# First cross attention of a decoder kernel: scores as 64-row matmuls, a new order of the work in a tile, and one pair of maxima in eight copied by ScalarE

## The chip, the cores and the metric

The kernel runs on one core of a Trainium2 chip. The core has TensorE (matmuls, results into PSUM), VectorE, ScalarE and GpSimd for elementwise work, and SyncE, whose queue (SP) issues most DMAs. The metric is the device time of one execution in microseconds (us). PE is TensorE in the rows, PEld its weight loads, DVE is VectorE, ACT is ScalarE, POOL is GpSimd.

## The reference, cut to what matters

A decoder of two layers; each has an attention part, a cross attention to 6404 context rows, and a mixture of experts. The change is in the cross attention of the first layer, with 1024 tokens, 8 heads of 16 features and no mask:

```python
    def _L0_xattn_ref(x, y, Wq, bq, Wk, bk, Wv, bv, Wo, bo):
        ...
        q = x @ Wq + bq
        k = y @ Wk + bk
        v = y @ Wv + bv
        ...
        weight = jnp.einsum('bhqd,bhkd->bhqk', q, k) * scale
        weight = jax.nn.softmax(weight, axis=-1)
        out = jnp.einsum('bhqk,bhkd->bhqd', weight, v)
        out = out.transpose(0, 2, 1, 3).reshape(B, SQ, D_EMBED)
        return out @ Wo + bo
```

## The kernel before, in words

`xattn0_stage` works in four units; unit u takes four heads (the first four in units 0 and 1, the last four in 2 and 3) and one half of the tokens (512). Queries and keys are float32 numbers split into bf16 parts. For a head the parts lie under one another on 128 rows (partitions): six groups of 16 query rows in `qs` (`QS_ROWS`) meet seven groups of 16 key rows in `ks` (`K_ROWS`), and a last group (`M_ROW0`, row 112) has ones in the keys and the negative row maximum, in three bf16 parts, in the queries. One matmul over 128 rows so gives score minus maximum. `qm` is a second copy of some query parts for the odd heads, on rows 64 to 127, for the maxima.

A unit goes through 51 tiles of 128 keys (`TILES0`). For a tile TensorE makes the scores of four heads (L1283, four matmuls 128x512 into the four banks of `psE`, in two groups of two heads, `scores(u, t, g)`), ScalarE their exponentials, two activations of 1024 columns (`weights`, L1223), and TensorE the weighing with the values (L1296, float32, eight matmul instructions on 32 columns each into `psO`, `weigh`). The code issues the scores of tile t + 1 ahead of the weighing of tile t. Scores of a group wait until the exponentials of that group's last scores are done; the weighing waits for both exponentials.

The maxima of a unit must be there before its first scores. They are made from an approximation with 64 rows: a "pair" is two heads, one on rows 0 to 63 and one on rows 64 to 127, 128 queries against a chunk of 496 keys (L1265, `maximum`), into two banks. A unit has 104 pairs (13 chunks of keys x 2 pairs of heads x 4 groups of queries). Those of unit 0 and the first 12 of unit 1 run ahead of the first tile; the others stand between the tiles of the unit before. There a pair takes two of the three banks `psM` in turn, and VectorE reduces each bank with one tensor_reduce (L1406, `take`). What uses these banks has an entry number; an entry waits for the first of the two reductions of the entry before:

```python
e.wait_ge(max_done, max(2 * entry - 1, 0))
```

`kinds_in_tile` gives each tile two uses of the banks, three in some (tiles 12, 24 and 36 in unit 0; 6, 14, 28, 36 and 41 in units 1 and 2). Some are not pairs: "place" (the maxima transposed, to be put into the query rows), "sums" and "output" (the end of the unit before). On TensorE a tile with two uses runs: scores 0, scores 1, use 1, weighing, use 2. A tile with three: scores 0, use 1, scores 1, use 2, weighing, use 3. The engines are in step by semaphores, and each runs its own list in the order written. In unit 2 the pairs run out after tile 44; unit 3 has none.

When a unit's last pair is reduced, VectorE takes the maximum over the chunks and splits it into bf16 parts (`give_maxima`), TensorE transposes it, ScalarE copies it into `mrow`, and SP places it with three DMAs. VectorE also does four folds of maxima in unit 0 (`fold_lead`) and four reciprocals at the start of each later unit (`invert`, L1482).

SP loads keys in blocks: a block is eight DMAs (seven groups of rows and the ones). In the opening stage it loads the first block of keys and the near queries (6 DMAs); ScalarE's queue issues the three DMAs for `qm`.

Of the kernel before, what the change touches and what calls it, by code (L numbers as in the profile page):

```python
# [16 lines left out]
P = 128  # L17
# [83 lines left out]
QM_PARTS = (0, 1, 0)  # L101


def load_far_queries(engine, k, d, u, loaded):
# [3 lines left out]
    for b, part in enumerate(QM_PARTS):  # L108
        r = 64 + 16 * b
        src = rows[:, part, :].rearrange("(h two f) n -> two f h n", f=16, two=2)[1]  # L110
        engine.dma_start(k.qm[r:r + 16, u, :, :], src).then_inc(loaded, 16)


def load_near_queries(engine, k, d, u, loaded):

    hg, cols = u // 2, slice(HALF * (u % 2), HALF * (u % 2) + HALF)
    rows = d.q0_dram[64 * hg:64 * hg + 64, :, cols]
    for r, part in QS_ROWS:
        engine.dma_start(k.qs[r:r + 16, u, :, :], rows[:, part, :].rearrange("(h f) n -> f h n", f=16))\
            .then_inc(loaded, 16)  # L120


def load_queries(engine, k, d, u, loaded):

    load_far_queries(engine, k, d, u, loaded)
    load_near_queries(engine, k, d, u, loaded)


def load_key_rows(sp, d, out, heads, cols, r, part, loaded):

    src = d.k0_dram[:, part, cols].rearrange("(h f) n -> f h n", f=16)
    sp.dma_start(out[r:r + 16], src[:, heads, :]).then_inc(loaded, 16)


def load_key_ones(sp, d, out, cols, loaded):

    sp.dma_start(out[M_ROW0:P], d.key_ones[:, cols].unsqueeze(1).to_broadcast([P - M_ROW0, 4, cols.stop - cols.start]))\
        .then_inc(loaded, 16)
# [21 lines left out]
def opening_stage(nc, k, d):  # L160

    with ExitStack() as ctx:
# [99 lines left out]
        with nc.Block() as block:  # L262
            @block.sync
            def _(sp):
# [18 lines left out]
                for rows in (k.qs[80:96, :, :, :], k.qs[112:P, :, :, :]):  # L283
                    sp.dma_start(rows.rearrange("p a b n -> p (a b n)"), d.x0_zeros).then_inc(zeroed, 16)
                sp.dma_start(k.qm[112:P, :, :, :].rearrange("p a b n -> p (a b n)"), d.x0_zeros[:, 0:8 * HALF])\
                    .then_inc(zeroed, 16)
# [6 lines left out]
                near, first_keys = slice(0, 4), slice(0, FIRST_KEYS)  # L293
# [31 lines left out]
                load_near_queries(sp, k, d, 0, k.q_first)  # L325
# [8 lines left out]
                sp.wait_ge(zeroed, 48)  # L334
# [77 lines left out]
            def _(e):  # L412
# [141 lines left out]
                load_far_queries(e, k, d, 0, k.q_first)  # L554
# [447 lines left out]
def xattn0_stage(nc, k, d):  # L1002
# [5 lines left out]
    with ExitStack() as ctx:  # L1008
# [4 lines left out]
        ks = sb("keys", [P, H0, KVP], BF16)  # L1013
        qs, qm = k.qs, k.qm
# [8 lines left out]
        maxima = sb("maxima", [P, 4, 4, CHUNKS0 + 1])  # L1023
        mneg, mres = sb("mneg", [P, 16]), sb("mres", [P, 16])
        mpart = sb("mpart", [P, 3, 16], BF16)
        mpf = sb("mpf", [P, 3, 16])
# [16 lines left out]
        psM = [ps(f"M{i}", [P, 512]) for i in range(3)]  # L1043
# [8 lines left out]
        def key_chunk(head, c):  # L1052

            return (k.ks0 if c < 4 and head < 4 else ks)[:, head, CHUNK0 * c:CHUNK0 * c + CHUNK0]

        def key_tile(head, t):

            return (k.ks0 if t < FIRST_KEYS // P and head < 4 else ks)[:, head, P * t:P * t + P]
# [3 lines left out]
        max_mm, max_done = sem("max_mm"), sem("max_done")  # L1062
        m_ready, m_tr, m_row, m_placed = sem("m_ready"), sem("m_tr"), sem("m_row"), sem("m_placed")
# [34 lines left out]
        in_tile = {}  # L1098
        entry, pair = EARLY + LEAD - COPIED_LEAD + 1, PAIRS + LEAD
        for u in range(UNITS):  # L1100
            for t in range(TILES0):
                for kind in kinds_in_tile(u, t):
                    if kind == "max" and pair == UNITS * PAIRS:
                        continue
                    in_tile.setdefault((u, t), []).append((kind, entry, pair // PAIRS, pair % PAIRS))
                    entry, pair = entry + 1, pair + (kind == "max")
        LAST_ENTRY = entry

# [4 lines left out]
        with nc.Block() as block:  # L1113
            @block.sync
            def _(sp):
                def load_keys(heads, cols, loaded):
                    for r, part in K_ROWS:
                        load_key_rows(sp, d, ks[:, heads, cols], heads, cols, r, part, loaded)
                    load_key_ones(sp, d, ks[:, heads, cols], cols, loaded)

                near, far = slice(0, 4), slice(4, 8)
# [5 lines left out]
                for u in range(1, UNITS):  # L1127
                    load_queries(sp, k, d, u, q_stack)
                for dst, src in ((wo[:], d.x0_wo), (sum_rows[:], d.sum_rows)):
                    sp.dma_start(dst, src).then_inc(load, 16)  # L1130
                def load_far_piece(n):

                    b, piece = n // (len(K_ROWS) + 1), n % (len(K_ROWS) + 1)
                    cols, loaded = FAR_BLOCKS[b], far_keys_in[b]
                    if piece < len(K_ROWS):
                        load_key_rows(sp, d, ks[:, far, cols], far, cols, *K_ROWS[piece], loaded)
                    else:
                        load_key_ones(sp, d, ks[:, far, cols], cols, loaded)

                for u in range(UNITS):  # L1140
# [3 lines left out]
                    for part in range(3):  # L1144
                        r = M_ROW0 + part
                        sp.dma_start(qs[r:r + 1, u, :, :],
                                     mrow[16 * part:16 * part + 16, :]).then_inc(m_placed, 16)
# [3 lines left out]
                    for t in range(0, TILES0, 2):  # L1151
# [8 lines left out]
                        if 2 <= g < 2 + 4 * (len(K_ROWS) + 1):  # L1160
# [23 lines left out]
            def _(e):  # L1184
                def put_maxima_in_rows(u, entry):
                    e.wait_ge(m_tr, u + 1)
                    if u:
                        e.wait_ge(m_placed, 48 * u)
# [27 lines left out]
                def weights(u, t, g):  # L1216
                    n = TILES0 * u + t
                    e.wait_ge(scored, 2 * n + (g + 1))
# [19 lines left out]
                for u in range(UNITS):  # L1238
                    for t in range(TILES0):
                        weights(u, t, 0)  # L1240
# [14 lines left out]
            def _(e):  # L1255
                T = nc.tensor
                e.wait_ge(k.q_first, 16 * (len(QM_PARTS) + len(QS_ROWS)))

                def maximum(u, pair, banks, done):

                    c, h, qt = pair_place(pair)
                    for j in range(2):
                        r = slice(64 * j, 64 * j + 64)
                        q = qm[r, u, h, P * qt:P * qt + P] if j else qs[r, u, 2 * h, P * qt:P * qt + P]
                        T.matmul(banks[j], q, key_chunk(4 * (u // 2) + 2 * h + j, c)[r, :],  # L1265
                                 start=True, stop=True).then_inc(done, 1)

                def free_banks(entry):

                    e.wait_ge(max_done, max(2 * entry - 1, 0))  # L1270
                    return psM[2 * entry % 3], psM[(2 * entry + 1) % 3]

                def next_maximum(u, pair, entry):
                    if u == 2 and pair % 8 == 0:
                        e.wait_ge(far_keys_in[(CHUNK0 * (pair // 8 + 1) - 1) // (KVP // 4)], 16 * (len(K_ROWS) + 1))
                    maximum(u, pair, [bank[:, 0:CHUNK0] for bank in free_banks(entry)], max_mm)

                def scores(u, t, g):
# [22 lines left out]
                def place_maxima(u, entry):  # L1301
                    e.wait_ge(m_ready, u + 1)
                    T.transpose(free_banks(entry)[0][0:48, 0:P], mpf[:].rearrange("p a b -> p (a b)"), ident[:])\
# [1976 lines left out]
```

## Time and profile before

| what | value |
|---|---|
| median of 3 runs | 2707.45 us (2706.44 to 2709.51) |
| span of the profiled execution | 2706.5 us |
| PE busy | 2391.5 us, 88% |
| DVE busy | 2051.9 us, 76% |
| ACT busy | 1528.1 us, 56% |
| mean granted TensorE clock | 0.929 |

The page gives no time of the profiled execution other than its span, from the first to the last instruction. Busy shares are over the whole kernel; the stage in question lies at about 341 to 970 us. The granted clock is 1.00 at 2.4 GHz and 0.50 at 1.2 GHz.

### The profile page before, as it was taken

The page shows a single profiled execution, that of the slowest core. Times are in us where ns is not written, and L with a number is a line of the kernel's source. Part 1 is how long each engine was busy: PE and PEld are TensorE (multiplying, and loading weights), DVE is VectorE, ACT ScalarE, POOL GpSimd, SP SyncE. Part 2 cuts the span into 40 slices and gives each one's busy share as a digit, 9 for nine tenths or more (in the row PEclk, how much of TensorE's full clock was granted, in tenths as well). Part 3 has the DMA queues.
Part 4 walks back from the last instruction along what each step waited for, and adds up shares of the span by engine and source line. Part 5 has one row for each costly group of instructions (what it writes and reads, how often), then busy time and mean ns, then how long its engine had stood idle before and what let it go on. Part 6 is the DMA issues. An engine that isn't in the chain of part 4 may idle for free. (4 is left out here: it accounts for less than half of the span.)

```text
span 2706.5 us, 33877 instructions
## 1 busy us (share of the span) xinstructions
PE 2391.5 (88%) x10276; PEld 872.1 (32%) x10276; DVE 2051.9 (76%) x3028; ACT 1528.1 (56%) x1858; POOL 302.4 (11%) x333
## 2 busy tenths in 40 slices
PE   6888677999999979998466599999999999997998
PEld 3555411222222224444122133323333333332443
DVE  5676698999995224344797888989999998976775
ACT  5555496777768843333443566666666666653111
POOL 5665500000000000000164100000000000000000
PEclk8898957999999989999698599999999999998998
DMA  5454471220001159954003331122113111111100
GB/s 142 134 166 140 132 109 35 62 66 27 26 24 29 31 111 215 212 152 117 17 0 65 77 96 30 29 64 71 30 30 105 30 30 29 31 36 69 47 0 8
DMA packets 198858, 191.06 MB, mean 71 GB/s; under 512 B 18288, under 2 KB 159125, under 8 KB 197905
## 3 DMA queue, kind: packets, MB, share of 16 engines
q1 hardware_dynamic: 198573, 189.13, 27.0%
q8 instruction: 82, 1.34, 0.2%
q14 instruction: 59, 0.48, 0.1%
q10 hardware_dynamic: 144, 0.10, 0.0%
HBM read 144.28 MB, written 41.42 MB: 69 GB/s over the span
## 5 line engine op out<-in xcount | busy, mean ns | idle before, releaser
L2802 DVE TENSOR_TENSOR y_acc<-y_acc,y_probs 128x1024 f32<-128x1024 f32 x400 | 486.8, 1217 | 35.1 <-ACT y_probs L2490 23.3
L2490 ACT ACTIVATE y_probs<-y_E,y_mask_bias 128x1024 f32<-128x1024 f32 x408 | 433.1, 1111 | 72.0 <-PE y_E L2582 63.9
L1223 ACT ACTIVATE x_probs<-x_E 128x1024 f32<-128x1024 f32 x408 | 396.6, 1022 | 136.2 <-PE x_E L1283 134.2
L1406 DVE TENSOR_REDUCE x_maxima<-x_M 128x1 f32<-128x496 f32 x660 | 410.5, 669 | 27.4 <-PE x_M L1265 17.1
L2591 PE MATMUL y_O<-y_probs,y_values 128*64 128x512 f32 x1632 | 400.1, 611 | 0.0
L2581 PE MATMUL y_E<-y_qa,y_ks 128*128 128x512 f16 x816 | 313.4, 384 | 1.5 <-ACT y_copied L2463 1.2
L2582 PE MATMUL y_E<-y_qb,y_ks 66*128 66x512 f16 x816 | 311.6, 382 | 0.0
L2463 ACT ACTIVATE y_copied<-y_M 128x1024 bf16<-128x1024 f32 (+1 forms) x164 | 162.4, 990 | 213.1 <-PE y_M L2545 213.1
L2740 DVE TENSOR_REDUCE y_maxima<-y_M 128x2 f32<-128x1024 f32 (+2 forms) x195 | 231.2, 1186 | 41.2 <-PE y_M L2545 31.4
L1874 DVE TENSOR_TENSOR f_hidden<-f_act_out,f_spread 128x512 f32<-128x512 f32 x160 | 110.7, 693 | 174.2 <-ACT f_act_out L1705 143.2
L1296 PE MATMUL x_O<-x_probs,x_values 128*32 128x512 f32 x1632 | 218.1, 606 | 0.4 <-ACT x_probs L1223 0.4
L1705 ACT ACTIVATE f_act_out<-f_b 128x512 f32<-128x512 f32 x160 | 95.4, 597 | 186.4 <-PE f_b L1764 184.2
L1283 PE MATMUL x_E<-qs,x_keys 128*128 128x512 bf16 x688 | 185.1, 382 | 4.1 <-ACT x_probs L1223 2.4
L1764 PE MATMUL f_b<-f_xnT,f_weights 128*128 128x512 f32 x320 | 167.7, 606 | 5.1 <-DMA f_weights<-f_w_in 4.8
L2545 PE MATMUL y_M<-y_ks,y_qa 64*128 64x512 f16 (+1 forms) x742 | 146.0, 390 | 27.3 <-DVE y_maxima L2740 22.4
L1769 PE MATMUL f_b<-f_hidden,f_weights 128*128 128x512 f32 x320 | 163.3, 593 | 0.0
L2591 PEld LDWEIGHTS y_O<-y_probs,y_values 128*64 128x64 f32 x1632 | 100.0, 137 | 167.3 <-issue 153.2
L2751 DVE TENSOR_TENSOR y_running<-y_running,y_copied 128x1024 bf16<-128x1024 bf16 x192 | 127.4, 664 | 9.3 <-ACT y_copied L2463 9.0
L1265 PE MATMUL x_M<-x_keys,qs 64*128 64x496 bf16 x298 | 116.8, 392 | 16.4 <-DVE x_maxima L1406 16.4
L2581 PEld LDWEIGHTS y_E<-y_qa,y_ks 128*128 128x128 f16 x816 | 80.0, 98 | 138.5 <-issue 42.4
L2999 PE MATMUL g_b<-g_w_in,g_xnT 128*128 128x512 f32 x256 | 117.4, 604 | 5.5 <-DVE g_gate L3069 4.0
L2545 PEld LDWEIGHTS y_M<-y_ks,y_qa 64*128 64x128 f16 x742 | 35.8, 93 | 262.8 <-DVE y_maxima L2740 165.4
(503 smaller groups left out, 3159.1 us busy)
## 6 DMA issues: line engine op xcount, KB each, us to landing
f_spread<-comb_dram SPq DMA_DIRECT2D x160, 256.0 KB, 5.9
y_values<-v_dram SPq DMA_DIRECT2D x208, 128.0 KB, 2.2
v_dram<-a_v_out SPq DMA_DIRECT2D x26, 512.0 KB, 2.6
k_dram<-a_k_parts SPq DMA_DIRECT2D x26, 512.0 KB, 3.3
x_values<-v_dram SPq DMA_DIRECT2D x100, 128.0 KB, 2.2
f_weights<-f_w_in SPq DMA_DIRECT2D x40, 256.0 KB, 8.8
y_ks<-k_dram SPq DMA_DIRECT2D x75, 128.0 KB, 2.8
v_dram<-a_v_out SPq DMA_DIRECT2D x26, 256.0 KB, 2.1
```

The costliest lines, as they stand in the source:

```text
L1223: nc.scalar.activation(probs[:, n % 2, 2 * g:2 * g + 2, :], psE[:, 2 * g:2 * g + 2, :], ACT.Exp).then_inc(exped, 1)
L1283: ins = T.matmul(psE[:, j, :], key_tile(4 * (u // 2) + j, t), qs[:, u, j, :], start=True, stop=True)
L1296: ins = T.matmul(psO[32 * j:32 * j + 32, :], values[:, i, 32 * j:32 * j + 32], probs[:, n % 2, j, :], start=(t == 0), stop=(t == TILES0 - ...
L1406: V.tensor_reduce(maxima[:, 2 * h + j, qt, c:c + 1], psM[(2 * entry + j) % 3][:, 0:CHUNK0], AX.X, ALU.max).then_inc(max_done, 1)
L1764: T.matmul(gate_ps[i % ITEM_SLOTS][:], weights[:, pair, 0:P], xnT[:, HALF * h:HALF * h + HALF], start=True, stop=True).then_inc(gate_mm, 1)
L2490: A(probs[:, i, :], psE[:, 2 * (i % 2):2 * (i % 2) + 2, :].rearrange("p a b -> p (a b)"), ACT.Exp, bias=mask_bias[:, bass.ds(c * TILES_IN_ ...
L2545: ins = T.matmul(out[:, j, 0:width(c)], qa[r, u, j, q0:q0 + P], ks1[r, u // 2 % 2, c * 512 + KVP * j:c * 512 + KVP * j + width(c)], start= ...
L2581: T.matmul(psE[:, 2 * slot + j, :], ks1[:, u // 2 % 2, keys], qa[:, u, j, :], start=True, stop=False)
L2582: ins = T.matmul(psE[:, 2 * slot + j, :], ks2[:, u // 2 % 2, keys], qb[:, u, j, :], start=False, stop=True)
L2591: ins = T.matmul(psO[u % 2][DH1 * j:DH1 * j + DH1, :], values[:, i, DH1 * j:DH1 * j + DH1], probs[:, i, 512 * j:512 * j + 512], start=Fals ...
L2740: V.tensor_reduce(maxima[:, u % 2, :, 2 * g, bass.ds(c, 1)], scores[:, :, 0:width(c)], AX.X, ALU.max)\
L2802: ins = V.tensor_tensor(acc[:, u % 2, :], acc[:, u % 2, :], probs[:, i, :], ALU.add)
```

## The change

- Each head now has 64 rows, twice: rows 0 to 63 of the old stack become "low" 0 and rows 64 to 127 "low" 1 (`row_place`). The even head of a pair lies on partitions 0 to 63, the odd one on 64 to 127. `qm` goes; the maxima use low 0 for both heads.
- The scores of two heads are four matmuls of 64 rows (two heads x two lows, the second accumulated onto the first) in place of two of 128. The shape of the results and the exponentials are the same.
- The order of a tile on TensorE is now scores 0, use 1, scores 1, use 2, weighing, use 3 if there is one.
- A pair with number 3 modulo 8 that stands between tiles is "spare": 37 pairs, 11 for unit 1 and 13 for each of units 2 and 3. ScalarE copies its two banks to SBUF as bf16 (one activation of 992 columns, or two of 496 where the banks are the third and the first), VectorE merges the copy into `spare_max` with a tensor_tensor max (not for the first of each unit), and at the unit's end reduces `spare_max` and copies the result into `maxima` (`take_spares`). An entry that follows a spare waits for the whole copy and for all the reductions before it. The spare itself waits as a pair does.
- By position in the tile, 19 spares are the first use (4 of them with two copies) and 18 the second (7 with two copies). ScalarE makes the copy of a second use after the first exponential of the next tile, that of a first use after the second exponential of the tile.
- A key block is 16 DMAs (one for each of two heads) in place of eight, queries of a unit 12 in place of nine, six of them for unit 0 on ScalarE's queue. The maxima are placed with two DMAs of three rows in place of three of one.

```diff
+LOW_ROWS = 64
+def row_place(r, head):
+    return r // LOW_ROWS, LOW_ROWS * head + r % LOW_ROWS
...
+                    if kind == "max" and pair % 8 == SPARE_PAIR:
+                        kind = "spare"
+                        spare_number[entry] = len(spare_number)
...
+                def copy_spare(entry):
+                    n = spare_number[entry]
+                    e.wait_ge(spare_mm, 2 * n + 2)
+                    if first_spare(n):
+                        if n:
+                            e.wait_ge(spare_taken, spare_unit(n) - 1)
+                        out = spare_max[:]
+                    else:
+                        e.wait_ge(spare_merged, merged_before(max(n - 1, 0)))
+                        out = spare[:, n % 2, :, :]
+                    banks = spare_banks(entry)
+                    heads = 2 // len(banks)
+                    for b, scores in enumerate(banks):
+                        ins = nc.scalar.activation(out[:, b:b + heads, :], scores[:, :, 0:CHUNK0], ACT.Copy)
+                    ins.then_inc(spare_copied, 1)
...
                         weights(u, t, 0)
+                        for kind, entry, _, _ in before[1:2]:
+                            if kind == "spare":
+                                copy_spare(entry)
                         if u and t == 0:
                             copy_output(u - 1)
                         weights(u, t, 1)
+                        for kind, entry, _, _ in before[2:]:
+                            if kind == "spare":
+                                copy_spare(entry)
+                        for kind, entry, _, _ in in_tile.get((u, t), ())[0:1]:
+                            if kind == "spare":
+                                copy_spare(entry)
...
                 def free_banks(entry):
 
-                    e.wait_ge(max_done, max(2 * entry - 1, 0))
+                    for before in (entry - 2, entry - 1):
+                        if before in spare_number:
+                            e.wait_ge(spare_copied, spare_number[before] + 1)
+                    e.wait_ge(max_done, max(taken_before[entry] - ((entry - 1) not in spare_number), 0))
...
-                    for j in (2 * g, 2 * g + 1):
-                        ins = T.matmul(psE[:, j, :], key_tile(4 * (u // 2) + j, t), qs[:, u, j, :],
-                                       start=True, stop=True)
-                    ins.then_inc(scored, 1)
+                    for low in range(2):
+                        for j in range(2):
+                            r = slice(64 * j, 64 * j + 64)
+                            ins = T.matmul(psE[:, 2 * g + j, :], key_tile(2 * (u // 2) + g, low, t)[r, :], qs[r, u, low, g, :],
+                                           start=(low == 0), stop=(low == 1))
+                            if low:
+                                ins.then_inc(scored, 1)
...
-                                e.wait_ge(m_placed, 48 * (nu + 1))
-                            scores(nu, nt, 0)
-                            if len(uses) == 3:
-                                use_banks(u, *uses.pop(0))
-                            scores(nu, nt, 1)
-                        if len(uses) == 2:
-                            use_banks(u, *uses.pop(0))
+                                e.wait_ge(m_placed, 32 * (nu + 1))
+                            for g in range(2):
+                                scores(nu, nt, g)
+                                if uses:
+                                    use_banks(u, *uses.pop(0))
                         weigh(u, t)
-                        if uses:
-                            use_banks(u, *uses.pop(0))
+                        for use in uses:
+                            use_banks(u, *use)
...
+                def merge_spare(n):
+                    if first_spare(n):
+                        return
+                    e.wait_ge(spare_copied, n + 1)
+                    e.wait_ge(spare_merged, merged_before(n))
+                    V.tensor_tensor(spare_max[:], spare_max[:], spare[:, n % 2, :, :], ALU.max).then_inc(spare_merged, 1)
...
+                def take_spares(u, entry):
+                    merge_spares_until(entry)
+                    e.wait_ge(spare_merged, merged_before(spares_through(u)))
+                    V.tensor_reduce(spare_top[:], spare_max[:], AX.X, ALU.max).then_inc(spare_taken, 1)
```

## Rows read from the trace of the kernel before

**Rows 1.** The page, costliest groups: count | busy us, mean ns | idle before, releaser.
```profile
L1223 ACT ACTIVATE x_probs<-x_E 128x1024 f32<-128x1024 f32 x408 | 396.6, 1022 | 136.2 <-PE x_E L1283 134.2
L1406 DVE TENSOR_REDUCE x_maxima<-x_M 128x1 f32<-128x496 f32 x660 | 410.5, 669 | 27.4 <-PE x_M L1265 17.1
```

**Rows 2.** Busy time by stretch: length, each engine, PEclk, DMA share, GB/s.
```profile
341.00:426.00 85.00, 61.16 (x225) 11.76 (x225) 80.34 (x142) 79.29 (x88) 0.28 (x1) 0.50 0.60 82
575.00:615.00 40.00, 37.29 (x225) 9.15 (x222) 36.31 (x59) 28.16 (x30) 0.00 (x0) 1.00 0.27 70
615.00:718.60 103.60, 99.69 (x610) 25.67 (x609) 98.14 (x163) 72.50 (x76) 1.26 (x1) 1.00 0.09 25
```

**Rows 3.** Timeline of one tile, TensorE: start us, length us, engine, line, operation.
```profile
601.06 1.04 PE L1283 MATMUL x_E<-qs,ks 128*128 128x512 bf16 x4
602.03 0.38 PE L1265 MATMUL x_M<-x_keys,qs 64*128 64x496 bf16 x1
...
602.34 1.07 PE L1296 MATMUL x_O<-x_probs,x_values 128*32 128x512 f32 x8
...
603.34 0.38 PE L1265 MATMUL x_M<-x_keys,qs 64*128 64x496 bf16 x1
...
603.66 1.04 PE L1283 MATMUL x_E<-qs,ks 128*128 128x512 bf16 x4
```

**Rows 4.** Timeline of a tile with three uses, TensorE and VectorE.
```profile
504.42 0.38 PE L1265 MATMUL x_M<-x_keys,qs 64*128 64x496 bf16 x1 [0.23 <-DVE x_maxima L1406]
...
504.73 0.60 PE L1283 MATMUL x_E<-qs,x_keys 128*128 128x512 bf16 x2
505.58 0.38 PE L1265 MATMUL x_M<-x_keys,qs 64*128 64x496 bf16 x1 [0.24 <-DVE x_maxima L1406]
...
505.89 1.06 PE L1296 MATMUL x_O<-x_probs,x_values 128*32 128x512 f32 x8
...
504.27 1.25 DVE L1406 TENSOR_REDUCE x_maxima<-x_M 128x1 f32<-128x496 f32 x2
```

**Rows 5.** Timeline of VectorE, the first reduction after the pair at 602.03.
```profile
602.45 0.68 DVE L1406 TENSOR_REDUCE x_maxima<-x_M 128x1 f32<-128x496 f32 x1
```

**Rows 6.** Timeline of a tile of unit 3, which has no pairs.
```profile
880.83 3.91 ACT L1223 ACTIVATE x_probs<-x_E 128x1024 f32<-128x1024 f32 x4 [0.27 <-PE x_E L1283]
...
881.16 1.06 PE L1296 MATMUL x_O<-x_probs,x_values 128*32 128x512 f32 x8
...
882.15 1.28 PE L1283 MATMUL x_E<-qs,x_keys 128*128 128x512 bf16 x4
```

**Rows 7.** Timeline, then busy time by stretch, second cross attention: 64-row pairs.
```profile
1502.43 0.64 PE L2545 MATMUL y_E<-y_ks,y_qa 64*128 64x512 f16 x2
1502.86 0.64 PE L2545 MATMUL y_O<-y_ks,y_qa 64*128 64x512 f16 x2
...
1502.00:1560.00 58.00, 32.72 (x130) 4.91 (x131) 54.75 (x68) 32.41 (x34) 0.00 (x0) 0.50 0.21 50
```

**Rows 8.** Groups of instructions by line: copies, merges, a wide reduction, reciprocals.
```profile
L1207 ACT ACTIVATE x_copied<-x_E 128x992 bf16<-128x992 f32 x78 | 71.7, 1005 | 14.8 <-PE x_E L1265 11.9
L1421 DVE TENSOR_TENSOR x_probs<-x_probs,x_copied 128x992 bf16<-128x992 bf16 x72 | 44.2, 674 | 0.0
...
L2740 DVE TENSOR_REDUCE y_maxima<-y_M 128x2 f32<-128x1024 f32 (+2 forms) x195 | 231.2, 1186 | 41.2 <-PE y_M L2545 31.4
...
L1482 DVE RECIPROCAL x_recip<-x_sums 128x128 f32<-128x128 f32 x16 | 14.3, 926 | 49.8 <-DVEq L1468 49.8
```

**Rows 9.** Timeline where unit 2's maxima are handed over.
```profile
703.75 0.37 DVE L1452 TENSOR_REDUCE x_mneg<-x_maxima 128x16 f32<-128x208 f32 x1
...
706.15 0.38 PE L1265 MATMUL x_M<-x_keys,qs 64*128 64x496 bf16 x1 [1.44 <-DVE x_maxima L1406]
```

**Rows 10.** Loads: the timeline of ScalarE's queue, and waits of SP's queue.
```profile
334.00 2.08 ACTq L111 DMA_DIRECT2D qm<-q_dram  x3
...
SPq L1146 <- ACT x_mrow L1189: 44.4, 1, 44.4
```

More of the change, by code:

```diff
@@ L100, with load_queries, load_key_rows, load_key_ones @@
 QS_ROWS = ((0, 0), (16, 1), (32, 0), (48, 0), (64, 2), (96, 1))
-QM_PARTS = (0, 1, 0)
-def load_far_queries(engine, k, d, u, loaded):
+LOW_ROWS = 64
+def row_place(r, head):
+    return r // LOW_ROWS, LOW_ROWS * head + r % LOW_ROWS
+def load_queries(engine, k, d, u, head, loaded):
     hg, cols = u // 2, slice(HALF * (u % 2), HALF * (u % 2) + HALF)
     rows = d.q0_dram[64 * hg:64 * hg + 64, :, cols]
[L108 to L119, printed above, removed]
-            .then_inc(loaded, 16)
[L123 to L138, printed above, removed]
+    for row, part in QS_ROWS:
+        low, r = row_place(row, head)
+        src = rows[:, part, :].rearrange("(h two f) n -> two f h n", f=16, two=2)[head]
+        engine.dma_start(k.qs[r:r + 16, u, low, :, :], src).then_inc(loaded, 16)
+def load_key_rows(sp, d, out, pairs, cols, row, part, loaded):
+    src = d.k0_dram[:, part, cols].rearrange("(h two f) n -> two f h n", f=16, two=2)
+    for head in range(2):
+        low, r = row_place(row, head)
+        sp.dma_start(out[r:r + 16, :, low, :], src[head][:, pairs, :]).then_inc(loaded, 16)
+def load_key_ones(sp, d, out, cols, loaded):
+    for head in range(2):
+        low, r = row_place(M_ROW0, head)
+        sp.dma_start(out[r:r + 16, :, low, :], d.key_ones[:, cols].unsqueeze(1).to_broadcast([16, 2, cols.stop - cols.start]))\
+            .then_inc(loaded, 16)
+KEY_PIECES = len(K_ROWS) + 1
 class Filler:
@@ L282, in _ @@
                 sp.dma_start(real[0:CTX, REST], d.real_keys[REST].partition_broadcast(CTX)).then_inc(spread_rest, 16)
[L283 to L286, printed above, removed]
+                for row in (80, 112):
+                    for head in range(2):
+                        low, r = row_place(row, head)
+                        sp.dma_start(k.qs[r:r + 16, :, low, :, :], d.x0_zeros).then_inc(zeroed, 16)
                 def store_k1(n):
@@ L1042, in xattn0_stage @@
         psO = ps("O", [P, 512])
-        psM = [ps(f"M{i}", [P, 512]) for i in range(3)]
+        psM_ring = ps("M", [P, 3, 512])
+        psM = [psM_ring[:, i, :] for i in range(3)]
         keys_in = {b: sem(f"keys_in{b}") for b in (1, 2, 3)}
@@ L1104, in xattn0_stage, with spares_through, spare_unit, first_spare @@
                         continue
+                    if kind == "max" and pair % 8 == SPARE_PAIR:
+                        kind = "spare"
+                        spare_number[entry] = len(spare_number)
                     in_tile.setdefault((u, t), []).append((kind, entry, pair // PAIRS, pair % PAIRS))
-                    entry, pair = entry + 1, pair + (kind == "max")
+                    entry, pair = entry + 1, pair + (kind in ("max", "spare"))
         LAST_ENTRY = entry
+        taken_before = [2 * (e - sum(s < e for s in spare_number)) for e in range(LAST_ENTRY + 3)]
+        def spares_through(u):
+            return SPARES_IN_FIRST + CHUNKS0 * (u - 1)
+        def spare_unit(n):
+            return next(u for u in range(1, UNITS) if n < spares_through(u))
+        def first_spare(n):
+            return n == 0 or n == spares_through(spare_unit(n) - 1)
+        def merged_before(n):
+            return n - sum(first_spare(i) for i in range(n))
+        def spare_banks(entry):
+            first = 2 * entry % 3
+            return [psM_ring[:, 2:3, :], psM_ring[:, 0:1, :]] if first == 2 else [psM_ring[:, first:first + 2, :]]
         def pair_place(pair):
@@ L1115, in _, with load_keys @@
             def _(sp):
[L1116 to L1121, printed above, removed]
+                def load_keys(pairs, cols, loaded):
+                    for row, part in K_ROWS:
+                        load_key_rows(sp, d, ks[:, pairs, :, cols], pairs, cols, row, part, loaded)
+                    load_key_ones(sp, d, ks[:, pairs, :, cols], cols, loaded)
+                near, far = slice(0, 2), slice(2, 4)
                 sp.wait_ge(k.q_rest, 32)
@@ L1127, in _ @@
                 for u in range(1, UNITS):
-                    load_queries(sp, k, d, u, q_stack)
+                    for head in range(2):
+                        load_queries(sp, k, d, u, head, q_stack)
                 for dst, src in ((wo[:], d.x0_wo), (sum_rows[:], d.sum_rows)):
@@ L1143, in _ @@
                     sp.wait_ge(m_row, u + 1)
[L1144 to L1147, printed above, removed]
+                    for head in range(2):
+                        low, r = row_place(M_ROW0, head)
+                        sp.dma_start(qs[r:r + 3, u, low, :, :], mrow[24 * head:24 * head + 24, :]).then_inc(m_placed, 16)
                     if u == UNITS - 2:
@@ L1274, in next_maximum, with next_spare @@
                     if u == 2 and pair % 8 == 0:
-                        e.wait_ge(far_keys_in[(CHUNK0 * (pair // 8 + 1) - 1) // (KVP // 4)], 16 * (len(K_ROWS) + 1))
+                        e.wait_ge(far_keys_in[(CHUNK0 * (pair // 8 + 1) - 1) // (KVP // 4)], 32 * KEY_PIECES)
                     maximum(u, pair, [bank[:, 0:CHUNK0] for bank in free_banks(entry)], max_mm)
+                def next_spare(u, pair, entry):
+                    if u == 2 and pair % 8 == SPARE_PAIR:
+                        e.wait_ge(far_keys_in[(CHUNK0 * (pair // 8 + 1) - 1) // (KVP // 4)], 32 * KEY_PIECES)
+                    maximum(u, pair, [bank[:, 0:CHUNK0] for bank in free_banks(entry)], spare_mm)
                 def scores(u, t, g):
@@ L1320, in use_banks @@
                         next_maximum(pair_unit, pair, entry)
+                    elif kind == "spare":
+                        next_spare(pair_unit, pair, entry)
                     elif kind == "place":
@@ L1466, in pass_on @@
                     if entry:
-                        e.wait_ge(max_done, 2 * entry)
+                        e.wait_ge(max_done, taken_before[entry])
                     e.sem_inc(max_done, 2)
```

93 lines of the change are left out of this document (56 added, 37 removed).

## The prediction

> **What bounds the kernel now.** I read the page first. The first cross attention is one of several stages; its exponentials take 396.6 us of ScalarE and its maxima 410.5 us of VectorE [rows 1]. Next the busy times by stretch. The stretch 341 to 426 us makes unit 0's maxima; the edits leave its matmuls, copies and reductions as they are. From 432 us on tiles run, with the next unit's maxima between them. In 615 to 718.6 us TensorE shows 99.7 of 103.6 us and VectorE 98.1, ScalarE only 72.5 [rows 2]. Two engines are full, so the order in time must say which of them sets the pace.
>
> In the timeline of one tile [rows 3] TensorE starts four scores at 601.06, a pair of maxima at 602.03, the weighing at 602.34, a second pair at 603.34 and the next scores at 603.66: 0.97 + 0.31 + 1.00 + 0.32 = 2.60 us. There is no hole in it; TensorE sets the pace. VectorE is only just fast enough: two reductions behind one another take 1.25 us, one 0.67, so they start 0.58 us apart [rows 1, 4], and four take 2.33 us.
>
> What the page doesn't show is the ring of banks. The maxima have three, a pair takes two, and a pair waits until the first reduction of the pair before is over (`free_banks`, max_done >= 2 * entry - 1). In the rows a pair starts at 602.03, its first reduction at 602.45 and lasts 0.68 [rows 3, 5]: the next pair can start 0.42 + 0.68 + 0.06 = 1.16 us after its predecessor. The 0.06 is from the three-pair tile, where the two reductions from 504.27 on are over at 505.52, and the pair starts at 505.58 [rows 4]. Today pairs stand 1.31 and 1.29 us apart, since either the weighing or the four scores lie between two of them: the ring's 1.16 us is hidden with 0.13 us to spare.
>
> **The three-pair tile is the new order, already run.** It issues scores, pair, scores, pair, weighing, pair. Its pairs start at 504.42 and 505.58, 1.16 apart, although only two scores lie between (504.73) [rows 4]. The weighing stands in the queue behind the waiting pair and starts at 505.89.
>
> **The change, part by part.**
>
> *Order of the tile, +38.6 us.* After the change each tile with two uses runs scores 0, pair 1, scores 1, pair 2, weighing. Pair 1 to pair 2 costs 1.16 us by the ring, not the 0.65 of its streaming. Pair 2 to weighing is 0.31 [rows 3], weighing to scores 0.99 (881.16 to 882.15) [rows 6], scores 0 to pair 1 2 x 0.216 = 0.43 (below). Sum: 2.89 us against 2.60, +0.29. Behind the waiting pair 2 stand the weighing and the next scores; for those the exponentials wait. They have room: 3.91 us for four in a row [rows 6] makes 1.95 of 2.89 us. VectorE needs 2.33 of 2.89, so it becomes idle where it was full. Units 0, 1 and 2 have 48, 46 and 39 such tiles before the pairs run out: 133 x 0.29 = 38.6 us. The 13 tiles with three pairs keep their order; together with the tile behind each they last as long as now plus one such 0.29, which is counted with that tile.
>
> *64-row scores, on the path at nothing.* Four matmuls of 128 rows become eight of 64, in pairs on different rows and banks. The trace has such pairs back to back in the second cross attention, 1502.43 to 1502.86: 0.43 us for a pair of 512 columns, at a granted clock of 0.50 (1.2 GHz); at 2.4 GHz that is 0.21 [rows 7]. One 128-row score takes (0.97 - 0.10)/4 = 0.22. So a pair costs as much as the score that it replaces. Weight loads double, but in these pairs they lie beside the matmuls. Bounds: 0 to +0.43 for scores 0 (no overlap in a pair).
>
> *Fewer changes of tile shape, saved and lost again.* A pair of maxima streams 496/512 x 0.215 = 0.21 us, and the weighing follows after 0.31: 0.10 us at each change of shape, four a tile (0.10 + 0.10 + 0.11 + 0.11 by the rows). Two go. Their 0.2 us lie between pair 1 and pair 2 or before pair 1; the first falls into the ring's wait, the second is in the sum above (0.43 instead of 0.53). The Trainium skill (TensorEngine Tiling (Array Packing), Key Properties) says that a change of tiling mode drains TensorE; the trace agrees with 0.10 us. By that rule alone the tile would fall to 2.39 us, which is the first rival. The same page of the Trainium skill (Restrictions and Gotchas, Gotcha 1) warns that row tiling raises the pressure on PSUM; in this trace that pressure is the ring's 1.16 us.
>
> *Pairs copied by ScalarE, +7.0 us.* 37 pairs are taken from VectorE: 74 reductions of 0.58 go, 34 merges of about 0.67 come [rows 8]. VectorE has slack after the change, so this relief is worth nothing. ScalarE gets 37 copies of 1.00 us. Where the spare is the tile's second use (18 times) its copy runs between two exponentials; the exponential behind it is late by 0.9 us, but the scores that need it fit before the ring's release. 0. Where it is the first use (19 times) pair 2 waits for the whole copy: 0.38 (matmul) + 0.04 + 1.00 + 0.06 = 1.48 instead of 1.16, +0.33 us. In four of these the banks aren't neighbours and two copies are needed, +0.5. 15 x 0.33 + 4 x 0.5 = 7.0. Bounds 0 and 19 x 0.6 = 11.
>
> *Reading the spare maximum out, +4.5 us.* At each hand-over of maxima TensorE waits for VectorE: 703.75 to the pair at 706.15, 1.44 us idle before it [rows 9]. Now a reduction of 128x992 bf16 comes ahead (nearest 1.19 us for 128x1024 [rows 8]; I take 1.2), a copy and a step between (0.3). 3 x 1.5 = 4.5, bounds 0 and 9.
>
> *VectorE's side work, -4 us.* Eight reciprocals of 0.93 [rows 8] and four folds stretch tiles today, for VectorE is full. Later 0.56 us of idle time takes in part of each: 12 x about 0.33. Bounds -8 and 0.
>
> *Loads, 0.* Queries: ScalarE issues six instead of three, 0.69 each (2.08 for three, from 334.00), so to 338.2, hardly later than SP's own and before the first matmul at 341.4 [rows 10]. Key blocks are split into twice the DMAs with the same bytes. SP waits 44.4 us for the first maxima row after these issues [rows 10], so 24 + 9 further issues fit. The row DMAs shrink from three to two. Bounds -1 and +4.
>
> *Unit 3* has no pairs: scores, weighing, two changes of shape as now. 0.
>
> Sum: 38.6 + 7.0 + 4.5 - 4 = 46.1 us. The page gives the profiled execution as its span of 2706.5; the median of the runs is 2707.45, 1 us above it. 2707.45 + 46.1 = 2753.6, say 2754.
>
> **Rivals.** *The ring doesn't bind (4%).* Then the two changes of shape are saved: 133 x (2.39 - 2.60) = -28 us, 2680. VectorE's 2.33 would allow it. Against it: the release at 505.58, 1.16 after 504.42.
>
> *The clock falls (6%).* TensorE gets 0.4 to 0.5 us of idle time in each tile. At the lower level a tile's streams double (about 0.86 weighing + 0.43 scores + 0.21 pair, and 0.21 later reductions): +1.7 us. In a quarter of the tiles +56, 2810. For it: the granted clock was 0.50 in 341 to 426 us, where TensorE waits between pairs. Against it: in 575 to 615 us, with 14 tiles at 2.86 us, it was 1.00 [rows 2].
>
> *Scores of 64 rows don't overlap (3%).* 133 x 0.43 + 51 x 0.86 = +101, with the forecast's terms 2855. Against it: rows 7.
>
> *Nothing moves (3%).* The saved changes and the wait cancel, 2707.
>
> Forecast 84%, its own range 2738 to 2775 (0.22 to 0.33 us a tile, the bounds of the other terms partly together). Differences under 0.2% (5 us) can't be told from none. Slower: 84 + 6 + 3 = 93%, same 3%, faster 4%. The range for 8 in 10 is 2733 to 2784.
>
> **What would show it.** Right: two-use tiles at 2.88 to 2.90 us; pair 1 to pair 2 at 1.16; TensorE idle before pair 2, released by VectorE; VectorE's busy share in 615 to 718 us down from 95% to some 80%; 3.2 to 3.4 us where a spare comes first. Wrong: tiles near 2.4 us, pairs closer than 1.1 us, a granted clock under 1.00 in the tiles, or scores that start 0.4 us apart within a pair.

## The result: 2.0% slower, and the profile after

| | before | after |
|---|---|---|
| median | 2706.94 us (4 runs) | 2764.06 us (4 runs, 2762.04 to 2766.49) |
| ratio | | 1.0205, 95% interval 1.0187 to 1.0224 |
| span of the profiled execution | 2706.5 | 2762.8 |
| tiles of units 0 to 2 | 426.02 | 479.83 |

Forecast were 2754 us and slower; measured are 57 us more than before, 46 were forecast. "Tiles of units 0 to 2" runs from the start of unit 0's first exponential to that of unit 3's, read from the timeline of each kernel. I use it below, because what lies outside this stretch changes by up to 7 us from one profiled execution to another.

The page after, the groups that answer to [rows 1] and the scores:

```profile
L1253 ACT ACTIVATE x_probs<-x_E 128x1024 f32<-128x1024 f32 x408 | 397.1, 1024 | 124.0 <-PE x_E L1348 122.3
L1472 DVE TENSOR_REDUCE x_maxima<-x_M 128x1 f32<-128x496 f32 x586 | 358.4, 667 | 111.7 <-PE x_M L1320 110.4
...
L1348 PE MATMUL x_E<-qs,x_keys 64*128 64x512 bf16 x1376 | 202.9, 380 | 8.0 <-ACT x_probs L1253 5.9
...
L1320 PE MATMUL x_M<-x_keys,qs 64*128 64x496 bf16 x596 | 117.1, 389 | 64.5 <-DVE x_maxima L1472 52.0
```

VectorE has 74 reductions fewer and spends 52 us less on them, and its idle time before them went from 27.4 to 111.7 us. TensorE now stands idle 64.5 us before pairs, 52.0 of them released by VectorE. VectorE was relieved and then mostly waited for TensorE, while TensorE waited for VectorE: what stands between them is a latency, not a load.

Busy time by stretch (columns as in [rows 2]), a stretch of unit 1 with its plain tiles:

```profile
633.00:735.00 102.00, 85.70 (x664) 22.41 (x660) 78.50 (x130) 71.65 (x78) 1.27 (x1) 1.00 0.08 24
```

TensorE fell from 96% to 84% of the time, VectorE from 95% to 77%; the granted clock stayed at 1.00.

The timeline of TensorE, a tile without a spare and one whose first use is a spare:

```profile
692.61 0.60 PE L1348 MATMUL x_E<-qs,x_keys 64*128 64x512 bf16 x4
693.05 0.37 PE L1320 MATMUL x_M<-x_keys,qs 64*128 64x496 bf16 x2
693.26 0.59 PE L1348 MATMUL x_E<-qs,x_keys 64*128 64x512 bf16 x4
694.19 0.38 PE L1320 MATMUL x_M<-x_keys,qs 64*128 64x496 bf16 x2 [0.33 <-DVE x_maxima L1472]
694.50 1.06 PE L1362 MATMUL x_O<-x_probs,x_values 128*32 128x512 f32 x8
695.50 0.61 PE L1348 MATMUL x_E<-qs,x_keys 64*128 64x512 bf16 x4
695.94 0.37 PE L1320 MATMUL x_M<-x_keys,qs 64*128 64x496 bf16 x2
696.15 0.59 PE L1348 MATMUL x_E<-qs,x_keys 64*128 64x512 bf16 x4
697.43 0.38 PE L1320 MATMUL x_M<-x_keys,qs 64*128 64x496 bf16 x2 [0.69 <-ACT x_copied L1269]
697.75 1.06 PE L1362 MATMUL x_O<-x_probs,x_values 128*32 128x512 f32 x8
698.75 0.60 PE L1348 MATMUL x_E<-qs,x_keys 64*128 64x512 bf16 x4
```

Against [rows 3]: scores 692.61 to scores 695.50 is 2.89 us, where it was 2.60. First to second pair is 1.14 us (693.05 to 694.19). Scores 0 to the pair is 0.44 and the pair to scores 1 0.21: no change of shape, and two 64-row matmuls lie beside each other. In the last tile the pair at 697.43 waits for ScalarE's copy, 1.49 us after the spare at 695.94, and this tile takes 3.25 us (695.50 to 698.75).

The timeline around the hand-over of unit 2's maxima, which answers to [rows 9], and the busy times of the stretches about it:

```profile
742.01 0.59 PE L1320 MATMUL x_M<-x_keys,qs 64*128 64x496 bf16 x2 [2.49 <-DVE x_maxima L1472]
...
743.89 1.60 PE L1362 MATMUL x_O<-x_probs,x_values 128*32 128x512 f32 x8
...
747.60 1.07 PE L1362 MATMUL x_O<-x_probs,x_values 128*32 128x512 f32 x8
```

```profile
738.50:742.00 3.50, 1.02 (x12) 0.11 (x4) 3.19 (x11) 1.16 (x2) 0.00 (x0) 0.94 0.00 0
742.00:745.50 3.50, 3.49 (x18) 0.67 (x20) 3.04 (x5) 1.02 (x1) 0.00 (x0) 0.57 0.00 0
745.50:750.00 4.50, 3.47 (x29) 0.95 (x29) 0.09 (x1) 3.69 (x5) 0.00 (x0) 1.00 0.10 29
```

TensorE is idle 2.49 us instead of 1.44. From 741.6 us on, while it still waits, the granted clock is 0.50 for a few us (a mean of 0.57 in the second stretch); the weighing takes 1.60 instead of 1.07.

### The profile page after: what moved, and what is told of

Its sections match the earlier page's. It is cut to its first block and busy times, and to the rows that moved or that the text cites. A ratio compares the mean times of both kernels' runs of the same rounds, so it can differ in the third digit from the quotient of the medians.

```text
span 2762.8 us, 35754 instructions
## 1 busy us (share of the span) xinstructions
PE 2388.2 (86%) x11092; PEld 876.5 (32%) x11092; DVE 2019.2 (73%) x2994; ACT 1561.5 (57%) x1906; POOL 302.0 (11%) x333
## 5 line engine op out<-in xcount | busy, mean ns | idle before, releaser
L2894 DVE TENSOR_TENSOR y_acc<-y_acc,y_probs 128x1024 f32<-128x1024 f32 x400 | 486.8, 1217 | 34.9 <-ACT y_probs L2582 23.4
L1472 DVE TENSOR_REDUCE x_maxima<-x_M 128x1 f32<-128x496 f32 x586 | 358.4, 667 | 111.7 <-PE x_M L1320 110.4
L1348 PE MATMUL x_E<-qs,x_keys 64*128 64x512 bf16 x1376 | 202.9, 380 | 8.0 <-ACT x_probs L1253 5.9
L1320 PE MATMUL x_M<-x_keys,qs 64*128 64x496 bf16 x596 | 117.1, 389 | 64.5 <-DVE x_maxima L1472 52.0
```

Of the source, the lines that this page charges most:

```text
L1348: ins = T.matmul(psE[:, 2 * g + j, :], key_tile(2 * (u // 2) + g, low, t)[r, :], qs[r, u, low, g, :], start=(low == 0), stop=(low == 1))
L1472: V.tensor_reduce(maxima[:, 2 * j + h, qt, c:c + 1], psM[(2 * entry + j) % 3][:, 0:CHUNK0], AX.X, ALU.max).then_inc(max_done, 1)
L2894: ins = V.tensor_tensor(acc[:, u % 2, :], acc[:, u % 2, :], probs[:, i, :], ALU.add)
```

## The experiments

All are compared with the kernel before on the same chip (2706.94 us for the change, 2707.17 for the four runs above it in the table, 2707.91 for the four below it). The last column is the stretch of the tiles of units 0 to 2.

| run | rows of a score | order | spares | median us | ratio, 95% interval | tiles, us |
|---|---|---|---|---|---|---|
| before | 128 | old | none | | 1 | 426.02 |
| rows64 | 64 | old | none | 2694.25 | 0.995 (0.9932 to 0.9967) | 411.52 |
| order | 128 | new | none | 2752.24 | 1.0163 (1.0128 to 1.0197) | 473.88 |
| rows64_order | 64 | new | none | 2744.61 | 1.0125 (1.0091 to 1.0160) | 460.96 |
| rows64_spare | 64 | old | 37 | 2756.53 | 1.0179 (1.0146 to 1.0212) | 475.27 |
| the change | 64 | new | 37 | 2764.06 | 1.0205 (1.0187 to 1.0224) | 479.83 |
| second_only | 64 | new | 18 | 2753.81 | 1.0191 (1.0152 to 1.0231) | 473.23 |
| first_only | 64 | new | 19 | 2756.94 | 1.0189 (1.0169 to 1.0209) | 474.74 |
| short_order | 64 | new | none | 2688.11 | 0.9932 (0.9911 to 0.9952) | 413.42 |
| short_rows64 | 64 | old | none | 2659.75 | 0.9827 (0.9809 to 0.9846) | 383.67 |

My theory: the ring of three banks, a latency of 1.16 us from pair to pair, sets the tile in the new order, and the spares add to it. The rivals: TensorE's own streaming and changes of shape set it; the 64-row scores cost; the spares' relief of VectorE pays.

**rows64: 64-row scores alone.** The whole change with the order put back and no spares.

```diff
-                            for g in range(2):
-                                scores(nu, nt, g)
-                                if uses:
-                                    use_banks(u, *uses.pop(0))
+                            scores(nu, nt, 0)
+                            if len(uses) == 3:
+                                use_banks(u, *uses.pop(0))
+                            scores(nu, nt, 1)
+                        if len(uses) == 2:
+                            use_banks(u, *uses.pop(0))
                         weigh(u, t)
-                        for use in uses:
-                            use_banks(u, *use)
+                        if uses:
+                            use_banks(u, *uses.pop(0))
...
-                    if kind == "max" and pair % 8 == SPARE_PAIR:
+                    if False:
...
-                    else:
-                        take_spares(u, entry)
```

> 64-row scores alone: the order of the tile as before (scores 0, scores 1, pair, weighing, pair), no spares. My theory (ring of three banks, 1.16 us from pair to pair): a tile streams 0.86 + 0.31 + 1.00 + 0.21 = 2.38 us on TensorE with two changes of shape, but the second pair and the next tile's first are only 0.21 + 0.86 = 1.07 us apart, so the ring holds it: 1.30 + 1.16 = 2.46 us instead of 2.60. 133 x -0.14 = -19 us, about 2688 us. Rival A (no ring, only the changes of shape count): 2.38 us a tile, -29 us, 2678. Rival B (it is the 64-row scores that cost the 57 us): about 2764.

Measured 2694.25 us. The timeline of TensorE shows the tile:

```profile
620.02 0.38 PE L1320 MATMUL x_M<-x_keys,qs 64*128 64x496 bf16 x2
620.24 1.03 PE L1348 MATMUL x_E<-qs,x_keys 64*128 64x512 bf16 x8
621.17 0.38 PE L1320 MATMUL x_M<-x_keys,qs 64*128 64x496 bf16 x2
621.49 1.06 PE L1362 MATMUL x_O<-x_probs,x_values 128*32 128x512 f32 x8
622.48 0.38 PE L1320 MATMUL x_M<-x_keys,qs 64*128 64x496 bf16 x2
```

Pair to pair is 1.15 us across the four scores (620.02 to 621.17), where the streaming needs 1.07, and 1.31 across the weighing: 2.46 us, as expected from the ring; 2.38 (rival A) was not reached. This part of the change is a gain of 14.5 us in the tiles and falsifies rival B. VectorE is near its own limit here too: its four reductions need 2.33 of the 2.46 us, so this tile alone doesn't separate the ring's latency from VectorE's load. It is the new order, where VectorE has idle time, that does (rows64_order and short_order below). This version is the only one here that computes everything and beats both kernels: 0.995 of before. The median moved less than the forecast 2688; the expectation took all 133 tiles at 0.14 us, but only 103 tiles of units 0 to 2 took 2.60 us before. These gained 13.7 us together; the other 50 changed by 0.8 us in sum, among them the eight that VectorE's reciprocals hold at 3.12 us, which stayed there.

**order: the new order alone, with the scores of before.**

```diff
-                            scores(nu, nt, 0)
-                            if len(uses) == 3:
-                                use_banks(u, *uses.pop(0))
-                            scores(nu, nt, 1)
-                        if len(uses) == 2:
-                            use_banks(u, *uses.pop(0))
+                            for g in range(2):
+                                scores(nu, nt, g)
+                                if uses:
+                                    use_banks(u, *uses.pop(0))
                         weigh(u, t)
-                        if uses:
-                            use_banks(u, *uses.pop(0))
+                        for use in uses:
+                            use_banks(u, *use)
```

> The kernel before with the new order alone: scores of 128 rows, no spares. Theory: as 64-row scores in the new order, but scores 0 to the first pair has a change of shape again, 0.10 us on the path; the one between the first pair and scores 1 is hidden in the ring's wait. 2.99 us a tile, 133 x 0.39 - 4 = +48 us, 2755. Rival A (no ring): TensorE's streaming stays the bound, four changes of shape as before, 2.60 us a tile, 2707.

Measured 2752.24 us, and tiles of 3.00 us. The reorder alone, with not one instruction more or less, costs 47.9 us in the tiles.

**rows64_order: rows and order, no spares.** The change with the last two edits of the first diff only.

> 64-row scores and the new order, no spares (VectorE reduces every pair). Theory: two-use tiles at 2.89 us as in the whole change, +39 - 4 = +35 us, about 2742; what lies between this and the whole change, some 22 us, is the spares'. Rival C (the spares make the whole loss, the order costs nothing): about 2690. Rival D (the spares' relief of VectorE pays part of it back): above 2764.

Measured 2744.61 us, tiles of 2.89 us. In the stretch of the tiles it is 34.9 us over before; the forecast's terms for the order and VectorE's side work were 38.6 - 4 = 34.6. From here to the whole change lie 18.9 us in the tiles, so rivals C and D fall. The plain tiles take 2.89 us with the spares and without them: that VectorE has fewer reductions to do changes nothing in them.

**rows64_spare: rows and spares in the old order.** The change with the order put back as in the first diff.

> 64-row scores and spares, but the old order of the tile. Theory: the spares cost here, too, and more. A spare in the first use holds the next pair 1.48 us instead of 1.30. A spare in the second use is issued last in its tile; its copy stands between two exponentials, so the second exponential starts about 1.3 us after the spare's matmul and the second scores of the next tile about 2.4 us after it instead of 0.64: +1.7 us for each of 18. With the hand-over 3 x 1.5: 31 + 3 + 5 = about +40 us over the run with 64-row scores alone, 2728. Rival D (VectorE's load counts, eight pairs' reductions less one are worth 0.15 us a tile): 20 us less than 64-row scores alone, about 2670.

Measured 2756.53 us: 63.8 us more in the tiles than rows64, where 40 were expected. The direction holds, the size doesn't. I had allowed the spare in a tile's first use +0.18 us; it costs 1.31 (in unit 0, 4.07 + 1.81 + 2.81 us against 3 x 2.46, from the starts of the first exponentials). TensorE's and ScalarE's timelines about one (matmuls at 694.48) show why that is wrong:

```profile
694.48 0.39 PE L1320 MATMUL x_M<-x_keys,qs 64*128 64x496 bf16 x2
694.80 1.07 PE L1362 MATMUL x_O<-x_probs,x_values 128*32 128x512 f32 x8
695.97 0.38 PE L1320 MATMUL x_M<-x_keys,qs 64*128 64x496 bf16 x2
696.88 0.61 PE L1348 MATMUL x_E<-qs,x_keys 64*128 64x512 bf16 x4 [0.53 <-ACT x_probs L1253]
697.80 0.61 PE L1348 MATMUL x_E<-qs,x_keys 64*128 64x512 bf16 x4 [0.31 <-ACT x_probs L1253]
```

```profile
694.92 1.00 ACT L1269 ACTIVATE x_copied<-x_M 128x992 bf16<-128x992 f32 x1 [1.31 <-PE x_M L1320]
695.81 3.77 ACT L1253 ACTIVATE x_probs<-x_E 128x1024 f32<-128x1024 f32 x4
```

The copy stands in ScalarE's list ahead of an exponential, the spare's matmuls behind both groups of scores: ScalarE waits 1.31 us for them, though the first scores, issued at 693.46, are done before, and the next scores then wait for the late exponentials. In the new order the spare's matmuls come one group of scores earlier, 0.44 us behind the first scores (695.50 and 695.94 in the change), and ScalarE's wait of 1.16 us for them is no longer than the 1.28 and 1.33 it waits for scores in tiles without a spare. So the new order is what the spares' place in ScalarE's list needs: the spares cost 18.9 us in it and 63.8 in the old one. But the new order itself costs 49.4 us (411.52 to 460.96), more than the 44.9 that it saves on them.

**short_order and short_rows64: rows64_order and rows64 with shorter reductions, and so a shorter latency of the ring.** The reductions of line 1472 read half of a bank, so half of each chunk is left out of the maxima. VectorE's load falls with the latency.

```diff
-                        V.tensor_reduce(maxima[:, 2 * j + h, qt, c:c + 1], psM[(2 * entry + j) % 3][:, 0:CHUNK0], AX.X,
+                        V.tensor_reduce(maxima[:, 2 * j + h, qt, c:c + 1], psM[(2 * entry + j) % 3][:, 0:CHUNK0 // 2], AX.X,
```

> 64-row scores and the new order without spares, but each reduction between the tiles reads only 248 of a bank's 496 columns, so half of the chunk is left out of the maxima. Nothing of TensorE's or ScalarE's work changes. Theory (the ring): pair 1 to pair 2 is 0.42 + the reduction + 0.06; if the reduction takes some 0.41 instead of 0.67 it is 0.89 instead of 1.16, and the tile 2.62 instead of 2.89. Three-pair tiles fall as well (0.27 for each wait). About 2744 - 133 x 0.27 - 8 = 2700. Rival E (it is the order of TensorE's own work, a dearer change of shape between scores and pairs, that costs 0.29): tiles stay at 2.89 us, 2744.

> 64-row scores in the old order without spares, reductions of 248 columns as in the run before (half of each chunk is left out of the maxima). Theory: here the ring holds only the gap of 1.07 us, which becomes longer than the ring's 0.89; TensorE alone sets 0.86 + 0.31 + 1.00 + 0.21 = 2.38 us instead of 2.46. 133 x -0.08 = -11 us and some us of three-pair tiles and of VectorE's side work, about 2675. Rival F (VectorE's load and not the ring's latency is what 2.46 shows): the tile would fall further than 2.38, which TensorE's streaming forbids; a tile above 2.40 would speak for another bound.

A group of VectorE between 430 and 830 us, then the timeline of TensorE, in short_order:

```profile
L1472 DVE TENSOR_REDUCE x_maxima<-x_M 128x1 f32<-128x248 f32 x596 | 220.0, 411 | 159.2 <-PE x_M L1320 155.9
```

```profile
639.95 0.61 PE L1348 MATMUL x_E<-qs,x_keys 64*128 64x512 bf16 x4
640.39 0.37 PE L1320 MATMUL x_M<-x_keys,qs 64*128 64x496 bf16 x2
640.60 0.60 PE L1348 MATMUL x_E<-qs,x_keys 64*128 64x512 bf16 x4
641.27 0.38 PE L1320 MATMUL x_M<-x_keys,qs 64*128 64x496 bf16 x2
641.58 1.07 PE L1362 MATMUL x_O<-x_probs,x_values 128*32 128x512 f32 x8
642.58 0.61 PE L1348 MATMUL x_E<-qs,x_keys 64*128 64x512 bf16 x4
```

The reduction fell by 0.26 us (667 to 411 ns), the distance of the pairs by 0.26 (1.14 to 0.88) and the tile by 0.26 (2.89 to 2.63). TensorE's instructions are the same; rival E falls. In rows64_order VectorE waits 0.47 us for TensorE in a plain tile (before the reductions at 722.04 and 724.93) and so isn't the bound there: what counts is how long a reduction lasts, and not VectorE's load. In the timeline of short_rows64 the tile is TensorE's alone, as expected:

```profile
620.59 1.03 PE L1348 MATMUL x_E<-qs,x_keys 64*128 64x512 bf16 x8
621.45 0.37 PE L1320 MATMUL x_M<-x_keys,qs 64*128 64x496 bf16 x2
621.75 1.07 PE L1362 MATMUL x_O<-x_probs,x_values 128*32 128x512 f32 x8
622.75 0.38 PE L1320 MATMUL x_M<-x_keys,qs 64*128 64x496 bf16 x2
622.97 0.38 PE L1348 MATMUL x_E<-qs,x_keys 64*128 64x512 bf16 x2
```

620.59 to 622.97 is 2.38 us. Rival F isn't separated by this run, since a lighter load of VectorE would end at TensorE's 2.38 us as well. The medians (2688.11 and 2659.75) came out 12 and 15 us under what I wrote: the shorter reductions also shorten the work ahead of the first tile, which I had left out (the first exponential starts at 426.00 and 424.39 us, at 431.69 before), and the tiles with VectorE's side work.

**second_only and first_only: spares in one position of the tile.**

```diff
-                    if kind == "max" and pair % 8 == SPARE_PAIR:
+                    if kind == "max" and pair % 8 == SPARE_PAIR and len(in_tile.get((u, t), ())) == 1:
                         kind = "spare"
+                        spare_chunks[pair // PAIRS].append(pair % PAIRS // 8)
...
-            return SPARES_IN_FIRST + CHUNKS0 * (u - 1)
+            return sum(len(spare_chunks[v]) for v in range(1, u + 1))
...
-                    step(V.tensor_copy(maxima[:, 0:4:2, SPARE_PAIR, c:CHUNKS0],
-                                       spare_top[:].unsqueeze(2).to_broadcast([P, 2, CHUNKS0 - c])))
+                    for c in spare_chunks[u]:
+                        ins = V.tensor_copy(maxima[:, 0:4:2, SPARE_PAIR, c:c + 1], spare_top[:].unsqueeze(2))
+                    step(ins)
```

(first_only has == 0.)

> The whole change, but only the 18 spares in a tile's second use; the other 19 pairs go to VectorE. The spare maximum is copied into its own chunks' columns alone, six or seven small copies at each hand-over. Theory: a second-use spare costs 0.1 to 0.2 us (2 to 3 us in all), the hand-overs 3 x 2.5 = 8 us, over the 2744 of no spares: about 2755. Rival D (spares pay by relieving VectorE): under 2744.

> The whole change, but only the 19 spares in a tile's first use. Theory: each holds the pair behind it for the whole copy, 0.35 to 0.4 us, 7 us in all, and the hand-overs 3 x 2.5 = 8 us: about 2759, some 4 us above the run with second uses alone. Rival G (both positions cost alike, the cost is ScalarE's time): the two runs within 1 us.

Measured 2753.81 and 2756.94 us, +12.3 and +13.8 us in the tiles over rows64_order. Both sets cost; neither pays. The difference between them, 1.5 us in the tiles and 3.1 in the medians, can't be told from none by the totals, so rival G isn't settled by them. It is settled by the tiles, from the starts of the first exponentials: in second_only a spare's tile and the next take 3.16 + 2.72 = 5.88 us, in first_only 4.00 + 2.14 = 6.14 (4.04 + 2.15 with two copies), against 2 x 2.89 = 5.78. So 0.10 us for a second use and 0.36 to 0.41 for a first one. Where the 0.10 comes from is seen in TensorE's timeline of second_only behind a spare in a second use:

```profile
521.66 0.37 PE L1321 MATMUL x_M<-x_keys,qs 64*128 64x496 bf16 x2
522.32 0.61 PE L1349 MATMUL x_E<-qs,x_keys 64*128 64x512 bf16 x4 [0.29 <-ACT x_probs L1254]
522.88 0.39 PE L1321 MATMUL x_M<-x_keys,qs 64*128 64x496 bf16 x2
```

The copy makes an exponential late, the second scores wait for it and start 0.66 us after the pair instead of 0.21, and the next pair comes 1.22 us after its predecessor instead of 1.14.

## Why the prediction was right, and where a size was off

*The bound and the mechanism.* The tile of 2.89 us, 1.14 to 1.16 us between the pairs, the tiles at 2.46 and 3.00 us in the other combinations: each came as the ring gives it. The tile whose first use is a spare takes 3.25 us, within the 3.2 to 3.4 written down. short_order ties the ring to the reduction's length, 0.26 us for 0.26. The three-pair tile of before [rows 4] had shown its 1.16 us.

*Order of the tile and VectorE's side work:* 34.6 us forecast, 34.9 measured (rows64_order).

*64-row scores:* on the path at nothing, as forecast; pairs on different rows start together (four matmuls in 0.44 us). Alone they are a gain of 14.5 us, since the old order uses the change of shape that they save.

*Spares, the mis-sized term:* 7.0 + 4.5 = 11.5 us forecast, 18.9 measured. The copy in a first use was sized well: 1.49 us from spare to pair against 1.48, 0.36 instead of 0.33 us a spare, and 0.41 instead of 0.5 with two copies. Three things were too small. A second use was put at nothing, on the ground that the late scores still fit before the ring's release; they miss it by 0.08 us (second_only), and a spare there costs 0.10 us. Spares near VectorE's side work cost more: the tile at place 10 of unit 1 takes 3.62 us with a merge and 3.13 without (the change against rows64_order), since VectorE works there without a gap in both, and the merge comes on top; seven tiles of units 0 to 2 show such 0.5 us. And the hand-overs cost 5.9 us in three, not 4.5: tiles of 6.58 and 7.61 us in units 0 and 1, where rows64_order has 4.05 and 4.14, partly given back by the tiles behind. The read-out itself was sized well: at 742 us TensorE waits 2.49 us against 1.06 in rows64_order, 1.43 more where 1.5 was written, while unit 2, whose pairs have run out, pays about 0.5. The rest is what falls into the same tiles: a spare in a first use (745.87), which the transposition of the maxima waits for, and at 742 us the lower clock.

*Loads:* forecast 0. Unit 0's first exponential starts 1.6 us later (433.29 against 431.69), within the bounds of -1 to +4; rows64 with the same loads starts at 431.48, so I don't ascribe it to them. The delay is there already at the first matmul of the maxima (343.08 us against 341.35), and the other versions with these loads start it anywhere from 341.13 to 343.57 us. *Unit 3:* forecast 0, measured +0.75 us from its first tile to its last (111.02 against 110.27). Every version with 64-row scores takes 111.0 to 111.4 us here, and every second tile 2.23 us instead of 2.20; so this small cost goes with the 64-row scores, which were put at nothing.

Together 34.9 + 18.9 + 1.6 + 0.75 = 56.2 of the 56.3 us between the spans. So the forecast fell short by 10 us, all of it in the spares, the opening and unit 3, and only 0.3 us of it in the order of the tile, the main term.

*The rivals.* "The ring doesn't bind" falls with every tile. "The clock falls" was given a quarter of the tiles; in the change it came for a few us at one hand-over only. In the plain tiles the granted clock was 1.00 at 84% busy.

## What to carry to other kernels

Before moving work between two waits, write down for each wait how long it takes from the issue of what it waits for to its release, and keep at least that much other work between the two. Here two gaps of 1.31 and 1.29 us became 1.14 (of which 0.65 was work) and 1.75, and what was cut from the work could not be gained. A place in the trace where the new order already happens, if only in 13 tiles of 204, told its time: 1.16 us from pair to pair there, 1.14 in the change. And relieving an engine that is 95% busy is worth nothing while another latency sets the pace; try each part of such a change alone, for one of them (the 64-row scores in the old order, 0.995) was worth keeping.

## What the runs showed of the hardware that I had not expected

In the four versions with spares TensorE waits 2.4 to 3.0 us at the hand-overs of units 0 and 1, eight waits in all. At six of them the granted clock went down to 0.50 for a few us, in some while TensorE still waited (741.6 in the change) and in others up to 1.1 us after it had begun again (739.3 in first_only). At two it stayed at 1.00: after 2.40 us of idle time at 578.7 in the change, and after 3.02 at 578.8 in rows64_spare, where a fall came later, at 597.9, behind a wait of 2.09 us. In the versions without spares the waits at these hand-overs are 0.8 to 1.6 us, and the clock stayed at 1.00, as it did in the tiles with 0.33 to 0.7 us of idle time each. So the fall goes with the long waits, but not with each of them, and what decides it is not shown here.

And the time of the stages that the edits don't touch varied by some 7 us between the profiled executions (the span less the stretch from unit 0's first exponential to the start of unit 3's last tile, and less what is ahead of it, is 1738.5 us before, 1738.6 in the change, 1735.0 in rows64, 1741.6 in rows64_order, and 1734.2 at the least, in short_order). Differences of 1 or 2 us had to be read from the tiles.
